# A state-space scan over 512 tokens at once instead of two halves, with one state of two channel tiles in a group

**Trace summary.** One profiled execution on the slowest core, in us unless ns is written; L12 is line 12 of the kernel. 1 busy time (PEld: TensorE's weight loads), 2 busy tenths in 40 slices (PEclk: granted clock), 3 DMA queues, 4 the chain that ended last, 5 costly groups with the idle time before them and its releaser, 6 DMA issues.

```text
span 2687.9 us, 36581 instructions
## 1 busy us (share of the span) xinstructions
PE 2329.5 (87%) x12184; PEld 1775.8 (66%) x12184; DVE 1969.3 (73%) x3073; ACT 1554.1 (58%) x3416; POOL 949.8 (35%) x872
## 2 busy tenths in 40 slices
PE   5998989778878878887997999998899999988677
PEld 4444357666656656665776788877688877767566
DVE  4755843689997679998536778774778885399995
ACT  1562730489884478985103666661566665489841
POOL 3022156200023200042765475754566664521110
PEclk8898999999999989999998999998899999999788
DMA  6233257032201041211331121211111211210000
GB/s 220 61 119 100 65 163 232 28 128 70 91 24 46 22 134 56 94 48 32 87 101 43 29 63 41 61 50 55 36 44 48 60 46 54 79 32 17 13 1 32
DMA packets 102817, 182.99 MB, mean 68 GB/s; under 512 B 10504, under 2 KB 19336, under 8 KB 102504
## 3 DMA queue, kind: packets, MB, share of 16 engines
q1 hardware_dynamic: 102632, 180.65, 22.6%
HBM read 150.27 MB, written 29.95 MB: 67 GB/s over the span
## 4 chain that ended last, share of the span: by engine, by line
PE 49%; DVE 24%; issue 9%; ACT 7%; POOL 1%; DMA 0%; DVEq 0%; SPq 0%; ACTq 0%; POOLq 0%
PE ps L765 43%; PE ps L779 4%; DVE m L1860 3%; DVE m L1887 2%; ACT tables L1432 2%; DVE f_lo L1649 2%; ACT m L1454 1%; DVE k_low L2077 1%; DVE tables L2077 1%; PE ps L926 1%; DVE k_rows L2084 1%; DVE f_hi L1648 1%; DVE k_rows L2087 1%; PE ps L1044 1%; DVE hT_lo L1677 1%
## 5 line engine op out<-in xcount | busy, mean ns | idle before, releaser
L703 POOL TENSOR_SCALAR w_hi<-w_in 128x512 fp32r<-128x512 f32 x351 | 250.8, 715 | 1212.1 <-DMA w_in<-units 514.7
L704 POOL TENSOR_TENSOR w_lo<-w_in,w_hi 128x512 fp32r<-128x512 f32 x351 | 480.0, 1367 | 29.3
L765 PE MATMUL ps<-hT_hi,w_lo 128*128 128x512 f32 x864 | 364.7, 422 | 47.6 <-DMA w_lo<-halves_scratch 11.9
L765 PE MATMUL ps<-hT_hi,w_hi 128*128 128x512 f32 x864 | 346.8, 401 | 0.0
L765 PE MATMUL ps<-hT_lo,w_hi 128*128 128x512 f32 x864 | 346.1, 401 | 0.0
L1887 DVE TENSOR_TENSOR_SCAN m<-m,m 128x1028 f32<-128x1028 f32 x128 | 301.6, 2356 | 8.5 <-ACT m L1454 2.0
L1432 ACT ACTIVATE tables<-ps,m 128x256 f32<-128x256 f32 x512 | 200.6, 474 | 68.6 <-PE ps L779 67.9
L765 PEld LDWEIGHTS ps<-hT_hi,w_lo 128*128 128x128 f32 x864 | 168.7, 195 | 88.8 <-issue 21.4
L1454 ACT ACTIVATE m<-m_rows,negA 128x256 f32<-128x256 f32 x512 | 218.6, 515 | 2.2 <-DVE m L1870 2.0
L779 PE MATMUL ps<-tables,m 128*128 128x128 f32 x1024 | 145.4, 285 | 82.3 <-DVE m L1887 73.3
L765 PE MATMUL ps<-g,g 128*128 128x128 f32 (+3 forms) x704 | 173.5, 395 | 35.9 <-ACT g L1512 14.1
(11 more groups left out here) (264 smaller groups left out, 5286.3 us busy)
## 6 DMA issues: line engine op xcount, KB each, us to landing
w_in<-units SPq DMA_DIRECT2D x362, 256.0 KB, 2.6
w_hi<-halves_scratch SPq DMA_DIRECT2D x57, 256.0 KB, 3.5
w_lo<-halves_scratch SPq DMA_DIRECT2D x57, 256.0 KB, 4.3
stack_scratch<-a SPq DMA_DIRECT2D x48, 256.0 KB
a<-stack_scratch SPq DMA_DIRECT2D x64, 192.0 KB, 4.4
m<-bc_scratch SPq DMA_DIRECT2D x16, 512.0 KB, 5.5
halves_scratch<-w_hi SPq DMA_DIRECT2D x29, 256.0 KB, 3.3
halves_scratch<-w_lo SPq DMA_DIRECT2D x29, 256.0 KB, 3.4
```

Source lines behind the costliest of these rows:

```text
L703: c["did"](nc.gpsimd.tensor_scalar(w_hi[:, r], w, 1.0, 1.0, ALU.mult, ALU.mult), s["unit_hi"])
L704: c["did"](nc.gpsimd.tensor_tensor(w_lo[:, r], w, w_hi[:, r].bitcast(F32), ALU.subtract), s["unit_split"])
L765: ins = T.matmul(out, lhsT, rhs, start=start, stop=stop)
```

**Old kernel.**

| what | value |
|---|---|
| median of three runs | 2691.25 us |
| profiled execution, its own time | 2689.72 us |
| its span | 2687.9 us |
| TensorE matmul busy | 2329.5 us (87%) |
| VectorE busy | 1969.3 us (73%) |
| ScalarE busy | 1554.1 us (58%) |
| GpSimd busy | 949.8 us (35%) |
| mean granted TensorE clock | 0.943 |
| scans (L1887), first to last start | 541.5 to 1242.4 us, x128 |

**Task.**

```
dt = softplus(ts @ W_dt.T + b_dt)                     # 512 tokens x 1024 channels
A = -exp(A_log)                                       # 1024 channels x 16 states
def step(state, inp):
    dA = exp(dt_t[..., None] * A)
    state = state * dA + (dt_t * u_t)[..., None] * B_t[:, None, :]
    y = einsum('bdn,bn->bd', state, C_t)
    return (state, y)
y = scan(step, 512 tokens) + x * D
y = (y * silu(gate)) @ W_out.T
```

**Modification.** The scan runs over all 512 tokens at once. A group is one state of two channel tiles, two segments of 513 columns, so a batch entry has again 4 x 16 = 64 groups, and no last states are kept. ScalarE makes two decays of 512 columns a group instead of four of 256, and makes them ahead of the state copies. The turned states use one PSUM bank (5), filled twice a group, the outputs two banks (6 and 7). The second half of a group's outputs goes into the next group, between the two fills, and the feed-forward piece stands behind the second fill. Time steps are made for one channel tile at a time, their scratch lies in the ring of raw weights, and the rows of B are broadcast in four loads at the start of a batch entry's scan.

```diff
-ARENA = 19300
+ARENA = 19560
...
-HL = L // 2
-QS = 8
-NG = 4
-PER_PAIR = 2 * N_ST // NG
-PER_HALF = DT // 2 * PER_PAIR
-SEG = HL + 1
+QS = 4
+NG = 2
+PER_PAIR = N_ST
+GROUPS = DT // 2 * PER_PAIR
+SEG = L + 1
...
+        m_bc = cut("m", N_ST * L, N_ST)
         m_C = cut("m", TT * N_ST, TT)
-        m_hT = const[:, CONST["cos"][0]:].rearrange("p (a c) -> p a c", a=2)
-
-        m_e, m_l, m_dt = cut("m_rows", 2 * HL, 2), cut("m_rows", 2 * HL, 2), cut("m_rows", 4 * HL, 4)
-        m_dtx = cut("m", 2 * HL, 2)
+        m_hT = const[:, CONST["cos"][0]:].rearrange("p (a c) -> p a c", a=TT)
+
+        m_e, m_l, m_dt = w_in[:, 0:2], w_in[:, 2:4], cut("m_rows", 4 * L, 4)
+        m_dtx = cut("m", 2 * L, 2)
 
...
+                    load_units(nxt + 3)
                     c["need"](s["m_rows_kept"])
                     sp.dma_start(bc_d[b], m_ssmT[R_DT:R_DT + N_ST, :]).then_inc(s["m_bc_out"], 16)
                     sp.wait_ge(s["m_bc_out"], 16 * (b + 1))
-                    load_bc(b, 0, 0)
-                    load_bc(b, 0, 1)
-                elif it[0] == "scan" and it[2:] in ((0, DT // 2 - 1, PER_PAIR // 2), (1, 0, 0)):
-
-                    load_units(first_unit[n] + RING_IN)
-
-                    sp.wait_ge(s["m_u"], (2 * b + 1) * PER_HALF - it[4])
-                    load_bc(b, 1, 0 if it[4] else 1)
+                    load_bc(b, 0)
+                elif it[0] == "scan" and it[2:] in ((0, 1), (0, 2), (0, 3)):
+                    load_bc(b, it[3])
+                    load_units(nxt)
+                elif it[0] == "fadd":
+                    sp.wait_ge(s["m_dt_sub"], DT * (2 - b))
                     load_units(nxt)
                 elif it == ("gqa", 0):
 
-                    sp.wait_ge(s["m_y"], B * 2 * PER_HALF * 2)
+                    sp.wait_ge(s["m_y"], B * GROUPS * TT)
...
+                n, pair = scan_group(b, j, g), b * (DT // 2) + j
+
+                def time_steps(j, r, bank):
+                    i = 2 * j + r
+                    mm(claim(bank, s["m_dt_clip"]), col("W_dt", i * P, (i + 1) * P)[0:R_DT], m_ssmT[0:R_DT, :], True, True, s["m_dt_pre"])
 
                 def states_turned(part):
 
-                    o, slot = claim(6 - part, s["m_hT_kept"]), n % G_RING * NG + 2 * part
-                    pe.wait_ge(s["m_h"], n + 1)
-                    for t in range(2):
+                    slot, back = n % G_RING * NG, TT * n + 2 * part
+                    if 5 in drained:
+                        pe.wait_ge(*drained.pop(5))
+                    if back:
+                        pe.wait_ge(s["m_hT_kept"], back)
+                    if part == 0:
+                        pe.wait_ge(s["m_h"], n + 1)
+                    for t in range(2 * part, 2 * part + 2):
                         for r in range(2):
-                            turn(o[:, (2 * t + r) * P:(2 * t + r + 1) * P], m_st[:, slot + r, 1 + t * P:1 + (t + 1) * P], s["m_hT"] if r and t else None)
-
-                def outputs(g, part):
-
-                    if (g, part) == (0, 0) and pair:
+                            turn(ps[:, 5, (2 * (t % 2) + r) * P:(2 * (t % 2) + r + 1) * P], m_st[:, slot + r, 1 + t * P:1 + (t + 1) * P],
+                                 s["m_hT"] if t % 2 and r else None)
+
+                def outputs(g, t):
+
+                    if (g, t) == (0, 0) and pair:
                         pe.wait_ge(s["m_y_kept"], 2 * pair)
                     need(s["m_hT_kept"])
-                    st = 2 * g + part
-                    for t in range(2):
-                        for r in range(2):
-                            ins = T.matmul(ps[:, 7, r * HL + t * P:r * HL + (t + 1) * P], m_hT[:, part, (2 * t + r) * P:(2 * t + r + 1) * P], ident,
-                                           start=(st, t, r) == (0, 0, 0), stop=(st, t, r) == (N_ST - 1, 1, 1), is_transpose=True)
+                    for r in range(2):
+                        ins = T.matmul(ps[:, 6 + r, t * P:(t + 1) * P], m_hT[:, t, r * P:(r + 1) * P], ident,
+                                       start=(g, t) == (0, 0), stop=(g, t) == (N_ST - 1, TT - 1), is_transpose=True)
                     ins.then_inc(s["m_y"], 1)
 
-                local = n - scan_group(b, 0, 0, 0)
+                def outputs_end(n):
+                    for t in range(2, TT):
+                        outputs(n % PER_PAIR, t)
+
+                def steps(j, g):
+                    return g in (0, 1) and j + 1 < DT // 2
+
+                local = n - scan_group(b, 0, 0)
                 if local == 0:
                     need(s["m_rows_kept"])
-                    time_steps(0)
+                    time_steps(0, 0, 5)
+                    time_steps(0, 1, 6)
                     for piece in ff_pieces(b, 0)[:-1]:
                         ff_piece(1 - b, *piece)
                 states_turned(0)
+                if local and not steps(j, g - 1):
+                    outputs_end(n - 1)
                 states_turned(1)
                 for piece in ff_pieces(b, local)[-1:]:
                     ff_piece(1 - b, *piece)
                 outputs(g, 0)
                 outputs(g, 1)
-                if g == 0 and (half, j) != (1, DT // 2 - 1):
-                    time_steps(j + 1)
-                if local == 2 * PER_HALF - 1:
-                    drained[7] = (s["m_y_kept"], 2 * pair + 2)
+                if steps(j, g):
+                    outputs_end(n)
+                    time_steps(j + 1, g, 5)
+                elif local == GROUPS - 1:
+                    outputs_end(n)
+                if local == GROUPS - 1:
+                    drained[5] = (s["m_hT_kept"], TT * (n + 1))
+                    for r in range(2):
+                        drained[6 + r] = (s["m_y_kept"], 2 * pair + 2)
 
...
+            def scan(b, j, g):
+                n, first = scan_group(b, j, g), scan_group(b, 0, 0)
+                local = n - first
+
+                def time_steps_1(j, r, bank):
 
                     need(s["m_dt_pre"])
-                    reuse("m_e", s["m_dt_sub"])
-                    i, at_dt = 2 * j % DT, 2 * j % 4
-                    for r in range(2):
-                        go(A(m_dt[:, at_dt + r], ps[:, 5, r * HL:(r + 1) * HL], ACT.Identity, bias=col("b_dt", i + r, i + r + 1)),
-                           s["m_dt_clip"] if r else None)
+                    i, before = 2 * j + r, 2 * (b * (DT // 2) + j - 1) + r
+                    if before >= 0:
+                        act.wait_ge(s["m_dt_sub"], before + 1)
+                    go(A(m_dt[:, i % 4], ps[:, bank], ACT.Identity, bias=col("b_dt", i, i + 1)), s["m_dt_clip"])
                     own(s["m_dt_clip"], 0)
                     own(s["act_step"], 0)
-                    did(A(m_e, m_dt[:, at_dt:at_dt + 2], ACT.Abs))
-                    go(A(m_e, m_e, ACT.Exp, scale=-1.0), s["m_dt_exp"])
+                    did(A(m_e[:, r], m_dt[:, i % 4], ACT.Abs))
+                    go(A(m_e[:, r], m_e[:, r], ACT.Exp, scale=-1.0), s["m_dt_exp"])
 
                 def time_steps_2():
 
                     own(s["m_dt_exp"], 0)
-                    go(A(m_l, m_e, ACT.Ln, bias=1.0), s["m_dt_ln"])
-
-                def last_kept(n):
+                    for r in range(2):
+                        go(A(m_l[:, r], m_e[:, r], ACT.Ln, bias=1.0), s["m_dt_ln"])
+
+                def states_kept(n, t):
+
+                    if t % 2 == 0:
+                        need(s["m_hT"])
+                    if n:
+                        act.wait_ge(s["m_y"], TT * (n - 1) + t + 1)
+                    st = n % PER_PAIR
+                    go(A(m_hT[:, t], ps[:, 5, t % 2 * 2 * P:(t % 2 + 1) * 2 * P], ACT.Copy, scale=m_C[:, t, st:st + 1]), s["m_hT_kept"])
+
+                def decays(n, r):
 
                     at = n - first
-                    if 0 <= at < PER_HALF:
-                        slot, st = n % G_RING * NG, at * NG
-                        act.wait_ge(s["m_h"], n + 1)
-                        go(A(m_last[:, st:st + NG].unsqueeze(2), m_st[:, slot:slot + NG, HL:SEG], ACT.Copy), s["m_last_kept"])
-
-                def states_kept(n):
-
-                    at = n - first
-                    for part in range(2):
-                        need(s["m_hT"])
-                        if n:
-                            act.wait_ge(s["m_y"], 2 * n + part - 1)
-                        st = 2 * (at % PER_PAIR) + part
-                        for t in range(2):
-                            go(A(m_hT[:, part, 2 * t * P:2 * (t + 1) * P], ps[:, 6 - part, 2 * t * P:2 * (t + 1) * P], ACT.Copy,
-                                 scale=m_C[:, 2 * (at // PER_HALF) + t, st:st + 1]), s["m_hT_kept"] if t else None)
-
-                def decays(n):
-
-                    at = n - first
-                    if at >= groups:
+                    if at >= GROUPS:
                         return
-                    pair, g = at // PER_PAIR % (DT // 2), at % PER_PAIR
-                    if g == 0:
+                    if at % PER_PAIR == 0:
```

(161 more changed lines are left out.)

3 lines of the change are left out of this document (removed).

**Outcome.** The kernel now needs 2.5% more time.

| what | before | after |
|---|---|---|
| median | 2693.41 us (2691.14 to 2695.85, 4 runs) | 2758.60 us (2752.27 to 2772.25, 4 runs) |
| ratio, 95% interval | 1 | 1.0252 (1.0227 to 1.0277) |
| profiled execution, its span | 2687.9 us | 2754.4 us |
| first to last scan start, first stage | 541.54 to 827.04, 285.5 us | 539.68 to 858.72, 319.0 us |
| the same, second stage | 953.89 to 1242.35, 288.5 us | 989.74 to 1309.36, 319.6 us |

The kernel became 2.5% slower. The two scan stages grew by 33.5 and 31.2 us, together 64.7 of the 66.5 us between the two spans, so nearly all of the loss lies in them. VectorE has no more work than before, and ScalarE has 65 us less.

What follows compares the result with a forecast made beforehand. VectorE was taken to bound the two scan stages. Per batch, 6.4 us saved less 4 us coming back gave 2.4 to 3 us, near 6 us for both: 2685 us, with 2668 to 2706 us holding it 8 times in 10.

Steps and rivals of the forecast that it cites:

- VectorE bounds the stages: Two scan stages: VectorE sets the time, busy for 39.04 of 40 us there before the change.
- Its fill and scan stay as they are: VectorE, each group: fill and scan keep costing 1.25 + 2.35 = 3.6 us, with 64 groups a batch of nearly the same width.
- What leaves VectorE and its waits: VectorE, a batch: skip operations 1.6 us less, input products 0.5 us less, waits for last states 4.3 us less; 6.4 us.
- The undisturbed ring: TensorE's cycle of fills, copies and feed-forward in a group: near 3.9 us with handovers, under VectorE's average of 4.5 us.
- a half-step: One of three TensorE pieces of 0.5 us each counted in a group's cycle of near 3.9 us.
- the feed-forward stretch: Feed-forward matmuls on TensorE between two of the timeline's rows, counted as 1.2 us of the group's cycle.
- The start: Start: wider first time steps on ScalarE, claimed to cost about 1 us.
- The end: End: two fills in series and then the copies, claimed to cost about 1.5 us.
- Bursts: Scan stages: with one PSUM bank filled twice a group, bursts should cost VectorE 1 to 2 us a batch.
- The sum: TensorE's group cycle near 3.9 us against VectorE's average group of about 290 / 64 = 4.5 us.
- The strongest way to the other side: Lower clock or busy ScalarE stretches TensorE's cycle to 4.8 us: 32 us, 2717 us; half likelier, 2701; slower given 0.31.

**Why the prediction was wrong.**

The main cause of the 65 us is that the turned states share one PSUM bank, which TensorE fills twice a group, with the feed-forward matmuls behind the second fill. Fill, ScalarE's copy, fill, feed-forward, output and the next fill then form one ring through TensorE and ScalarE, and VectorE waits for it. In undisturbed groups the ring is fast enough: from 600 to 640 us VectorE is busy for 38.91 of 40 us. But it hands on every delay that comes in at the time steps: of the 43.5 us for which VectorE waited for the ring in the first stage, 42.8 lie in three stretches that each begin at a channel pair's time steps.

In the changed kernel TensorE also finishes a group's outputs ahead of the time steps, and its next fill waits until ScalarE has read them. With this drain taken out and one bank kept the kernel took 2762.42 us (ratio to the kernel before 1.0269); with the drain out and two banks for the fills it took 2674.97 us (0.9948). So with one bank the drain costs nothing measurable, and the bank is the cause. With one bank and the drain, and only the feed-forward put between the two fills, it took 2708.42 us (1.0070); with only ScalarE's copies put ahead of its decays, 2729.57 us (1.0143).

- VectorE bounds the stages: right before the change, not after it, where it stood still for 50 of 322 us in the first stage. Its fill and scan stay as they are: right. They took 1.25 and 2.35 us before, 1.24 and 2.38 after.
- What leaves VectorE and its waits is 6.4 us a batch entry, 13 us in all: right in size, but hidden. The wait for the last states was 4.3 us in the first stage and 7.4 in the second, and is gone. The skip operations fell from 14.0 to 11.2 us in the whole kernel and the input products from 11.1 to 9.8. The two stages of the kernel with two banks for the fills were 13 us shorter than before the change (561.0 against 574.0).
- The undisturbed ring takes near 3.9 us: right. Two second fills stand 3.84 us apart in the trace (700.36 and 704.20). Its terms were off and made up for each other: a half-step is 0.43 us and not 0.5, and the feed-forward stretch 1.47 us (700.77 to 702.24) and not 1.2.
- The start costs about 1 us: not seen in the first stage, whose first scan came 1.9 us earlier (539.68 against 541.54). The end costs about 1.5 us more: right in size. VectorE's wait for outputs at the end of the stage was 3.1 us before and 4.9 us after.
- Bursts cost VectorE 1 to 2 us a batch entry: this step failed. The fill's wait for its slot and the feed-forward product's wait for TensorE came to 43.5 us in the first stage and 44.0 in the second. The sum compared averages, 3.9 us of ring against 4.5 us of VectorE. But in some 26 of the 63 steps from scan to scan VectorE takes 3.45 us, before and after, and the longer steps make the average. So behind a delay the ring, at 3.84 us, wins nothing back in the short groups. The delays are long: at a time step ScalarE puts its own work and two decays ahead of the copies (TensorE idle for 2.62 us at 648.83), and at the logarithm two table loads of 1.28 us (5.30 us at 749.69). And in those stretches the clock is at the lower level, where the same ring took 6.18 us.
- The feed-forward product has no buffer against this: VectorE needs the projection of the group before, and that stands behind a second fill which now waits for copies. That wait alone is 22.4 us in the first stage, 10.90 us of it in one place. The three groups of state buffers stand only between VectorE's fill and TensorE's turns, and didn't absorb the delays.
- The strongest way to the other side was named with part of the mechanism, a ring pushed past 4.5 us by the lower clock or a busy ScalarE. But it was spread as 0.3 us each over all groups with feed-forward work and priced at 32 us, then halved, where the waits came in a few long pieces behind time steps. The kernel took 2758.60 us, outside the range of 2668 to 2706 us.

A rule would have warned of it: the Trainium skill, Perfetto Trace Analysis, section "Optimizing Tensor Performance", says that independent groups of matmuls should rotate through different PSUM banks, so that reading out one overlaps with the next. The runs agree: 1.0269 with one bank for the fills and 0.9948 with two.

Two things stay open. One is which part of a time step starts the delay: taking out the wait for ScalarE's read of it changed nothing, and putting the copies ahead of the decays took back 1.1%; the table loads and the rest of ScalarE's work weren't varied. The other is how much of the loss is the lower clock and how much the waits at either clock. The clock of the two stages fell from 0.95 and 0.94 to 0.90 and 0.91, and was 0.93 and 0.94 with two banks. Two spare matmuls a group in the short waits left the stages at 0.91 and the time at 2763.57 us (ratio 1.0311). They took 25 us off TensorE's waits in the first stage and nothing off VectorE's, so the short waits aren't what VectorE loses; the long ones weren't filled. The Trainium skill, TensorE: Matmul & The Clock Gate, section "A second HAM failure mode: psum-queue depth-cycling", tells of a kernel in which small idle times between groups of matmuls that cycle through PSUM made the clock go up and down. No run here shows that the short waits do this, or that filling them helps.

**What to carry to other kernels.**

Before two PSUM banks that TensorE fills and ScalarE empties are merged into one, write the ring down in order: which matmuls stand between a fill and the next use of its bank, and which of them could cover the copy. Compare that ring with the bounding engine's shortest group and not with its average, and at both levels of the clock, since it has to win back every delay; and list the places where ScalarE has other work ahead of its copies, as the delays come in there. Where the bank can't be spared, put independent matmuls between fill and refill: here that alone took the loss from 2.5% to 0.7%.

**What the runs showed of the hardware.**

- Two decays of 512 columns took 1.33 us in a row, where four of 256 had taken 1.71 us. The 65 us that this, fewer table loads and no copies of last states saved on ScalarE bought nothing, since VectorE bounded the stages before and waited for TensorE's ring after.
- TensorE's feed-forward matmuls of 512 columns follow each other every 0.23 us at the full clock and every 0.43 us at the lower level (565.41 and 565.84 us of the changed kernel). The stages with the long waits had a lower granted clock (0.90 and 0.91, against 0.93 and 0.94 with two banks for the fills), and the lower clock stretched the very ring that made the waits.
- VectorE's busy time told nothing of the loss: 1969.3 us before and 1968.9 us after, for 65 us more.
